# The first pair's plain units alternate between two weight chunks, and the first weight piece is handled slice by slice

**Profile.** One profiled execution on the slowest core, in us unless ns is written; L12 is line 12 of the kernel. 1 busy time (PEld: TensorE's weight loads), 2 busy tenths in 40 slices (PEclk: granted clock), 3 DMA queues, 4 the chain that ended last, 5 costly groups with the idle time before them and its releaser, 6 DMA issues.

```text
span 1353.1 us, 18323 instructions
## 1 busy us (share of the span) xinstructions
PE 1320.8 (98%) x5814; PEld 1088.1 (80%) x5814; DVE 1105.1 (82%) x899; ACT 589.6 (44%) x716; POOL 866.9 (64%) x568
## 2 busy tenths in 40 slices
PE   6989999999999999999999999999999999999996
PEld 5768888888888888888888888888888888888885
DVE  6998999659997599866998669985899759997554
ACT  3333445433554345542455333553345433454434
POOL 4764587637777377674786746776486754967453
PEclk9999999999999999999999999999999999999998
DMA  9949578865779567794777928789297792787303
GB/s 234 225 96 251 133 171 236 220 147 125 187 218 221 123 142 191 227 224 88 172 202 223 222 62 200 203 218 221 63 201 205 215 209 76 174 238 210 82 0 124
DMA packets 210403, 236.15 MB, mean 175 GB/s; under 512 B 30082, under 2 KB 193922, under 8 KB 210306
## 3 DMA queue, kind: packets, MB, share of 16 engines
q1 hardware_dynamic: 194850, 202.46, 63.4%
q10 hardware_dynamic: 15456, 32.52, 6.6%
HBM read 201.33 MB, written 33.55 MB: 174 GB/s over the span
## 4 chain that ended last, share of the span: by engine, by line
PE 91%; DVE 5%; DMA 1%; issue 1%; ACTq 1%; ACT 0%; POOL 0%; SPq 0%; DVEq 0%
PE psum L1092 16%; PE psum L1094 16%; PE psum L1101 16%; PE psum L1136 14%; PE psum L1128 14%; PE psum L1130 14%; DMA raw<-weight 1%; DVE wblk L426 1%; DVE x L541 1%; DVE xs L485 0%; DVE xs L426 0%; ACTq L770 0%; DVE ring_lo L508 0%; DVE xs L474 0%; POOL ring_lo L1029 0%
## 5 line engine op out<-in xcount | busy, mean ns | idle before, releaser
L1029 POOL TENSOR_TENSOR ring_lo<-wcl,ring_hi 128x512 fp32r<-128x512 f32 x248 | 356.6, 1463 | 375.9 <-ACT ring_hi L790 375.9
L1029 POOL TENSOR_TENSOR ring_lo<-wblk,ring_hi 128x512 fp32r<-128x512 f32 x264 | 435.7, 1677 | 91.1 <-ACT ring_hi L790 91.0
L1092 PE MATMUL psum<-ring_hi,xc_hi 128*128 128x512 f32 x1024 | 401.4, 392 | 12.9 <-ACT ring_hi L790 11.9
L790 ACT CAST ring_hi<-wblk 128x1024 fp32r<-128x1024 f32 x228 | 239.3, 1054 | 388.9 <-PE psum L1136 197.3
L1094 PE MATMUL psum<-ring_hi,xc_lo 128*128 128x512 f32 x1024 | 399.6, 390 | 0.0
L1128 PE MATMUL psum<-ring_hi,xs 128*128 128x512 f32 x888 | 347.7, 392 | 2.8 <-DVE x L541 2.8
L1130 PE MATMUL psum<-ring_hi,xs 128*128 128x512 f32 x888 | 346.6, 390 | 0.0
L1101 PE MATMUL psum<-ring_lo,xc_hi 128*128 128x512 f32 x1024 | 255.4, 389 | 0.0
L541 DVE TENSOR_TENSOR x<-psum,x 128x1024 f32<-128x1024 f32 x145 | 172.8, 1208 | 88.4 <-PE psum L1136 76.4
L790 ACT CAST ring_hi<-wcl 128x1024 fp32r<-128x1024 f32 x124 | 130.1, 1051 | 262.7 <-PE psum L1101 140.1
L1136 PE MATMUL psum<-ring_lo,xs 128*128 128x512 f32 x888 | 238.5, 391 | 3.7 <-POOL ring_lo L1029 1.8
(11 more groups left out here) (57 smaller groups left out, 613.9 us busy)
## 6 DMA issues: line engine op xcount, KB each, us to landing
raw<-weight SPq DMA_DIRECT2D x1008, 128.0 KB, 4.1
x<-x SPq DMA_DIRECT2D x32, 1024.0 KB, 6.1
raw<-x SPq DMA_DIRECT2D x248, 128.0 KB, 4.2
out<-x ACTq DMA_DIRECT2D x28, 1024.0 KB, 6.7
out<-x SPq DMA_DIRECT2D x6, 512.0 KB, 3.6
raw<-weight ACTq DMA_DIRECT2D x16, 128.0 KB, 8.5
raw<-x ACTq DMA_DIRECT2D x8, 128.0 KB, 7.0
out<-x SPq DMA_DIRECT2D x2, 384.0 KB, 3.2
```

The source lines that it names most:

```text
L790: nc.scalar.copy(ring_hi[:, g % RING, :], unit_source(n, u)).then_inc(hi_ready, 1)
L1029: last = nc.gpsimd.tensor_tensor(ring_lo[:, g % RING, half], unit_source(n, u)[:, half], ring_hi[:, g % RING, half].bitcast(F32), ALU.subt ...
L1092: nc.tensor.matmul(acc, xc_hi[:, 2 * w + k, rows], hi, start=first(t) and k == 0, stop=False, skip_group_check=True)
```

**Timings so far.**

| | before |
|---|---|
| median of 3 runs | 1355.78 us (1355.77 to 1356.08) |
| the profiled execution: time / span | 1354.97 / 1353.1 us |
| PE busy | 1320.8 us (98%) |
| DVE busy | 1105.1 us (82%) |
| POOL busy | 866.9 us (64%) |
| ACT busy | 589.6 us (44%) |
| DMA | 236.15 MB, mean 175 GB/s |
| chain that ended last | PE 91%, DVE 5%, DMA 1%, issue 1%, ACTq 1% |

**Task.**

```python
# x (8, 512, 2048) f32, weight (16, 2048, 2048) f32, ids (8,), lengths (8,), conv_w (1, 1, 5)
x = x + einsum('bsi,boi->bso', x, weight[ids])
y = (sum of x over the first length columns) / length         # one mean for each row (b, s)
x = x + x * sigmoid(conv1d(y, conv_w, pad=2))[:, :, None]
```

**Change tried.**

- The first pair's plain units run as C(0,0), C(0,1), C(1,0), C(1,1), C(0,2), C(0,3), C(1,2), C(1,3) instead of chunk 0 whole, then chunk 1 whole.
- The second chunk's four pieces of 128 rows by 8 slices become two pieces of 2 slices and two of 4 slices by half the rows, as chunk 0 already had. A run of a "first" piece is 256 bytes, of a "next" piece 512 bytes, of a whole-chunk piece 1 KB.
- The first weight piece is turned and rounded in two instructions of one slice each. TensorE multiplies the first slice before the second is rounded.
- ScalarE issues its halves of the later pieces in another order among its roundings.

```diff
-ORDER_FIRST = [("C", c, u) for c in range(2) for u in range(4)] + [...]
+ORDER_FIRST = [("C", c, 2 * h + u) for h in range(2) for c in range(2) for u in range(2)] + [...]

-    pieces = [("x first", 0), ("w first", 0), ("x first", 1), ("w first", 1),
-              ("x next", 0), ("x next", 1), ("w next", 0), ("w next", 1)]
-    pieces += [("w", 0, 1, 1, z) for z in range(ZS)]
+    pieces = [("x first", 0), ("w first", 0, 0), ("x first", 1), ("w first", 0, 1), ("w first", 1, 0), ("w first", 1, 1),
+              ("x next", 0), ("x next", 1), ("w next", 0, 0), ("w next", 0, 1), ("w next", 1, 0), ("w next", 1, 1)]

+            def turn_first_w(to):
+                s = PIECE[("w first", 0, 0)]
+                dve.wait_ge(raw_loaded[s], LOAD_INC)
+                loaded = raw[s][:, :, :].rearrange("p c i -> p (c i)").rearrange("p (c t i) -> p c t i", t=2, i=BLK)
+                for t in range(2):
+                    nc.vector.transpose(to[:, t].rearrange("p (c b) -> p c b", b=BLK), loaded[:, :, t]
+                                        ).then_inc(turned if t else first_turned, 1)

 # VectorE's order
             turn(("x first", 0), staged[:, 0:2, :])
             lo_plain_x(0, 0)
-            turn(("w first", 0), wcl[:, 0:2, :])
+            turn_first_w(plain_w[0][:, 0:2, :])
             prepare_band(range(2))
             turn(("x first", 1), staged[:, 2:4, :])
-            turn(("w first", 1), wcl[:, 2:4, :])
+            turn(("w first", 0, 1), plain_w[0][:, 2:4, :])
             lo_plain_x(0, 1)
+            for u in range(2):
+                turn(("w first", 1, u), plain_w[1][:, 2 * u:2 * u + 2, :])
             for h in range(2):
                 turn(("x next", h), staged[:, 4:8, h * HALF:(h + 1) * HALF])
             for h in range(2):
-                turn(("w next", h), wcl[:, 4:8, h * HALF:(h + 1) * HALF])
+                turn(("w next", 0, h), plain_w[0][:, 4:8, h * HALF:(h + 1) * HALF])
             lo_plain_x(0, 2)
             lo_plain_x(0, 3)
-            for z in range(ZS):
-                turn(("w", 0, 1, 1, z),
-                     wblk[:, 2:4].rearrange("p s j o -> p (s j) o")[:, :, z * P:(z + 1) * P])
+            for h in range(2):
+                turn(("w next", 1, h), plain_w[1][:, 4:8, h * HALF:(h + 1) * HALF])

+            def round_first_w():
+                act.wait_ge(first_turned, 1)
+                nc.scalar.copy(ring_hi[:, 0, :ROWS], wcl[:, 0, :]).then_inc(first_rounded, 1)
+                act.wait_ge(turned, turns("w first", 0, 0))
+                nc.scalar.copy(ring_hi[:, 0, ROWS:], wcl[:, 1, :]).then_inc(hi_ready, 1)

 # ScalarE's order
-            load_head(("w first", 0), first_w(0, adapter))
+            load_w_first(0, 0)
             load_head(("x first", 1), first_x(1))
             round_plain_x(0, 0)
-            load_head(("w first", 1), first_w(1, adapter))
+            load_w_first(0, 1)
+            round_first_w()
+            load_w_first(1, 0)
+            load_w_first(1, 1)
+            round_plain_x(0, 1)
+            round_w(0, ("C", 0, 1))
             for h in range(2):
                 load_head(("x next", h), next_x(h))
-            round_w(0, ("C", 0, 0))
-            load_head(("w next", 0), next_w(0, adapter))
-            load_head(("w next", 1), next_w(1, adapter))
-            round_plain_x(0, 1)
-            load_head_w(0)
-            round_w(0, ("C", 0, 1))
-            load_head_w(1)
-            load_head_w(2)
-            load_head_w(3)
+            load_w_next(0)
+            round_w(0, ("C", 1, 0))
+            round_w(0, ("C", 1, 1))
+            load_w_next(1)
             round_plain_x(0, 2)
             round_plain_x(0, 3)
-            round_w(0, ("C", 0, 2))
-            round_w(0, ("C", 0, 3))
-            for u in range(4):
-                round_w(0, ("C", 1, u))
+            for c in range(2):
+                for u in range(2, 4):
+                    round_w(0, ("C", c, u))

 # TensorE
+            def first_unit():
+                pe.wait_ge(first_rounded, 1)
+                pe.wait_ge(x_lo_dve, x_los_dve(0, ("u", 0)))
+                for k in range(2):
+                    hi = ring_hi[:, 0, k * ROWS:(k + 1) * ROWS]
+                    if k == 1:
+                        pe.wait_ge(hi_ready, 1)
+                    for t in range(ST):
+                        acc = psum[:, plain_at(0, 0, t), t % 2, :]
+                        rows = slice(t * P, (t + 1) * P)
+                        nc.tensor.matmul(acc, xc_hi[:, k, rows], hi, start=k == 0, stop=False, skip_group_check=True)
+                        nc.tensor.matmul(acc, xc_lo[:, k, rows], hi, start=False, stop=False, skip_group_check=True)
+                wait_lo(0, ("C", 0, 0))
...
-            for c in range(2):
-                for w in range(4):
-                    u = chunk_unit(0, c, w)
-                    plain(0, u, range(ST), lambda t: w == 0, w == 3 and c == 0).then_inc(unit_used, 1)
+            first_unit()
+            for _, c, w in ORDER_FIRST[1:8]:
+                u = chunk_unit(0, c, w)
+                plain(0, u, range(ST), lambda t: w == 0, w == 3 and c == 0).then_inc(unit_used, 1)
```

More of the change, by code:

```diff
@@ L36 @@
          ("P", 4, 0), ("P", 4, 1)]
-ORDER_FIRST = [("C", c, u) for c in range(2) for u in range(4)] + [("P", r, v) for r in (2, 1, 5, 6, 3, 7, 4) for v in range(2)]
+ORDER_FIRST = [("C", c, 2 * h + u) for h in range(2) for c in range(2) for u in range(2)] + [("P", r, v) for r in (2, 1, 5, 6, 3, 7, 4) for v in range(2)]
 ORDER_LAST = [("C", 0, 0), ("C", 0, 1), ("C", 0, 2), ("C", 0, 3), ("P", 2, 0), ("P", 2, 1),
@@ L211, in lora_gate_program @@
         turned = sem("turned")
+        first_turned = sem("first_turned")
+        first_rounded = sem("first_rounded")
         t_made = sem("t_made")
@@ L278, in first_x, with first_w, next_w @@
             return x_first[bass.ds(0, 1), 1][:, :, :, :, u * 2 * BLK:(u + 1) * 2 * BLK]
-        def first_w(u, adapter):
-            return w_first[bass.ds(adapter, 1), 0, 1][:, :, :, :, u * 2 * BLK:(u + 1) * 2 * BLK]
+        def first_w(c, u, adapter):
+            return w_first[bass.ds(adapter, 1), c, 1][:, :, :, :, u * 2 * BLK:(u + 1) * 2 * BLK]
         def next_x(h):
             return x_first[bass.ds(0, 1), 1][:, :, :, 8 * h:8 * (h + 1), 4 * BLK:8 * BLK]
-        def next_w(h, adapter):
-            return w_first[bass.ds(adapter, 1), 0, 1][:, :, :, 8 * h:8 * (h + 1), 4 * BLK:8 * BLK]
+        def next_w(c, h, adapter):
+            return w_first[bass.ds(adapter, 1), c, 1][:, :, :, 8 * h:8 * (h + 1), 4 * BLK:8 * BLK]
         @block.sync
@@ L323, in _ @@
             adapter = adapter_of(0)
-            load(("w first", 0), first_w(0, adapter))
+            load(("w first", 0, 0), first_w(0, 0, adapter))
             load(("x first", 1), first_x(1))
-            load(("w first", 1), first_w(1, adapter))
+            load(("w first", 0, 1), first_w(0, 1, adapter))
+            for u in range(2):
+                load(("w first", 1, u), first_w(1, u, adapter))
             for h in range(2):
                 load(("x next", h), next_x(h))
-            for h in range(2):
-                load(("w next", h), next_w(h, adapter))
-            for z in range(ZS):
-                load_w(0, 1, 1, z, adapter)
+            for c in range(2):
+                for h in range(2):
+                    load(("w next", c, h), next_w(c, h, adapter))
             for z in range(ZS):
@@ L642, in _ @@
             staged = xs32[:, 0:4].rearrange("p a j r -> p (a j r)").rearrange("p (k r) -> p k r", r=ROWS)
+            plain_w = (wcl, wblk[:, 2:4].rearrange("p s j o -> p (s j) o"))
             turn(("x first", 0), staged[:, 0:2, :])
             lo_plain_x(0, 0)
-            turn(("w first", 0), wcl[:, 0:2, :])
+            turn_first_w(plain_w[0][:, 0:2, :])
             prepare_band(range(2))
             turn(("x first", 1), staged[:, 2:4, :])
-            turn(("w first", 1), wcl[:, 2:4, :])
+            turn(("w first", 0, 1), plain_w[0][:, 2:4, :])
             lo_plain_x(0, 1)
+            for u in range(2):
+                turn(("w first", 1, u), plain_w[1][:, 2 * u:2 * u + 2, :])
             for h in range(2):
@@ L771, in load_head, with load_w_first, load_w_next @@
                                   ).then_inc(raw_loaded[s % RAWS], 16)
-            def load_head_w(z):
-                load_head(("w", 0, 1, 1, z), w_v[bass.ds(adapter, 1), 1, z, 1])
+            def load_w_first(c, u):
+                load_head(("w first", c, u), first_w(c, u, adapter))
+            def load_w_next(c):
+                for h in range(2):
+                    load_head(("w next", c, h), next_w(c, h, adapter))
             def round_w(n, u):
@@ L779, in round_w @@
                     act.wait_ge(unit_used, g - RING + 1)
-                if n == 0 and u[:2] == ("C", 0):
-                    act.wait_ge(turned, turns("w first", u[2]) if u[2] < 2 else turns("w next", 1))
+                if n == 0 and u[0] == "C":
```

(16 more changed lines are left out.)

**After the run.** Change in run time: +0.14%.

| | before | after |
|---|---|---|
| median | 1355.59 us (20 runs, 1354.39 to 1358.29) | 1358.05 us (20 runs, 1356.91 to 1360.03) |
| the profiled execution: time / span | 1354.97 / 1353.1 us | 1356.91 / 1355.1 us |
| PE busy | 1320.8 us | 1322.1 us |
| DVE busy | 1105.1 us | 1104.1 us |

The changed kernel takes 1.0014 times as long (95% interval 1.0008 to 1.0020): about 1.9 us more, small but clear; the plain difference of the two medians is 2.46 us. The profiled spans differ by 2.0 us. The changed kernel's profiled execution is the fastest of its 20.

A forecast was written before the change was run, and what follows sets the result against it. The prediction took VectorE's backlog in the first pair to set the end: 1355.8 − 2.1 (start, third unit) + 2.1 (longer waits for VectorE) + 0.7 (later transfers) = 1356.5 us, range 1353.2 to 1359.2 us.

The forecast's parts named there:

- TensorE begins about 1.1 us sooner: Start of the first pair: turning and rounding the first weight piece slice by slice drops half of each, about 1.1 us.
- a 1.05 us wait ahead of its third unit: TensorE's wait at 25.42 us should go, since four units now need only first pieces; 1.05 us.
- longer waits for VectorE between 60 and 90 us: First pair, 60 to 90 us: TensorE, arriving 2.1 us sooner, waits 2.1 us longer for VectorE, whose work is unchanged.
- added idle time: VectorE in the first pair: later transfers add 0 to 2 us of idle, most likely 0.7 us.
- worse case: First pair: late halves delay VectorE 2 us, lower TensorE clock adds some 1.5 us; near 1359.3 us; chance of slower 0.15.

**Why the prediction was right.**

The main cause of the slower time is VectorE's queue, which runs late in the first pair; a low clock of TensorE in the first pair's last block product adds to it. In every one of nine traces that product started 37.02 to 37.13 us after VectorE's first addition out of PSUM, while TensorE's first matmul lay anywhere from 10.07 to 13.58 us. The addition came at 63.87 us before, and at 64.59, 64.86 and 65.97 us in the three traces that are the changed kernel's up to there. In the two traces of the changed kernel itself the last product started 0.64 and 2.00 us later than before, and at the low clock it took 1.15 and 1.35 us longer. From the second pair's start to the end of the span it is 1246.2 us before and 1246.6 and 1246.7 us in these two, so nearly all of that delay reaches the end.

The times point the same way, with less force. Put alone into the kernel before, 0.7 us of extra VectorE work gave 1357.4 us against 1356.2 us (ratio 1.0001 to 1.0019), but in its trace the second pair started only 0.32 us later and most of a 3.4 us longer span arose further on. With part of VectorE's new idle time filled by its own work the changed kernel took 1356.4 us (0.9993 to 1.0011), against 1357.7 us without that on the same chip (1.0000 to 1.0019). The intervals overlap, so the traces carry this more than the medians do.

- *TensorE begins about 1.1 us sooner, and a 1.05 us wait ahead of its third unit goes.* Right: the first matmul came 1.42 us sooner, and the wait is gone. But in the profiled execution 0.37 us of the sooner start was left a few microseconds later (16.58 against 16.95 us), because twelve matmuls ran at the low clock there instead of six. In the second trace of the changed kernel it was eight, and 1.19 us was left.
- *That lead turns into longer waits for VectorE between 60 and 90 us.* Right in kind, but it is gone by 66 us: the product that needs VectorE's first addition starts 1.27 us behind it in both kernels. From 57 to 66 us TensorE's waits rose from 1.02 to 2.86 us; from 66 to 90 us they are 3.9 us in both. The wait ahead of the last product grew from 1.49 to 2.99 us for another reason: before, a stretch at half clock from 90 us on took up half of it. With VectorE delayed in the kernel before and no such stretch, it was 3.02 us.
- *VectorE's work stays the same, and its added idle time, 0.7 us in the likeliest case, moves the end.* That VectorE's queue moves the end was right; the 0.7 us came out by luck. At the first x block VectorE was 2.78 us behind: its waits for transfers and for ScalarE had grown from 10.4 to 12.1 us (the totals just below), and one addition took 1.64 us instead of 0.56 us. From there to the first addition out of PSUM the same operations took 2.06 us less, which left 0.72 us; why they did was not tested. In the second trace VectorE was 4.02 us behind at that block and 2.10 us at the addition.
- *A low clock behind the longer wait, about 1.5 us, only as a worse case.* It happened, in both traces of the changed kernel: the product behind the wait took 6.89 and 7.09 us instead of 5.7. The forecast of 1356.5 us left this term out of the likeliest case, and its sum for the worse one, 1359.3 us, lay just outside its own range. The profiled execution, with 1.15 us from the clock, took 1356.91 us; the median of 1358.05 us, 1.55 us above the forecast, belongs to executions that were not traced. With twelve unused matmuls filling the wait the product took 5.66 us, but unfilled waits of the same length were followed by the full clock in two of six traces, so the filling's effect is not shown.

The sum of the two profiled executions of the result, as measured: +0.64 us (VectorE's addition) + 1.15 us (low clock in the product) − 0.18 us (a wait for ScalarE that is gone) = 1.61 us at the start of the second pair. The closing convolutions start 1.51 us later than before; with their matmuls now at the low clock too, they end 0.4 us later again, which makes the 2.0 us of the span.

VectorE's waits up to 64 us (total us, times, longest), kernel before:

```profile
DVE xs L426 <- DMA raw<-x: 6.1, 3, 5.0
DVE wcl L426 <- DMA raw<-weight: 3.2, 3, 1.6
DVE xc_lo L467 <- ACT xc_hi L798: 1.1, 1, 1.1
```

changed kernel:

```profile
DVE xs L429 <- DMA raw<-x: 8.7, 3, 5.4
DVE wblk L429 <- DMA raw<-weight: 1.3, 2, 0.7
DVE xc_lo L479 <- ACT xc_hi L822: 1.1, 1, 1.1
DVE wcl L429 <- DMA raw<-weight: 1.0, 2, 0.7
```

Why VectorE waits more is argued, not shown. Before, it turned eight pieces as they landed and then had the x remainders of slices 4 to 7 to do; now ten pieces stand ahead of those remainders. With ScalarE's halves issued earlier the 3.09 us wait fell to 1.37 us, but a 1.80 us wait for a rounding took its place and the first addition stayed at 64.83 us. Whether the finer pieces by themselves land more slowly was not measured.

The size of the clock's part also stays open. With the first weight piece turned and rounded whole, VectorE's first addition came at 64.61 us as in the changed kernel's first trace, but the full clock followed the wait of 3.01 us: the second pair started 1.23 us sooner, and that execution took 1355.3 us against 1356.91 us. Yet the kernel's median was 1358.2 us, and filling the wait moved the median by some 0.65 us, within the uncertainty. Whether the change makes the low clock likelier there is not shown: the kernel before, as it stands, has one trace.

**What to carry to other kernels.**

Look for the engine whose queue runs in a fixed order without gaps up to the last wait, and measure a change by what it does to that queue: here 1.4 us won at TensorE's start bought nothing, and VectorE's first addition, 0.7 and 2.1 us later in two traces, took the first pair's last product with it. Read more than one trace of each kernel: two traces of the same one differed by 1.4 us in that addition. Where the pieces of a transfer are put in another order, look at which of that engine's work needs no transfer, and whether it still stands where the engine would wait. A wait of TensorE can cost more than the wait, if a low clock falls on work behind it that nothing absorbs: 1.15 and 1.35 us here, and nothing where another wait followed.

**What the runs showed of the hardware.**

- The same idle time of TensorE led to different clocks. Waits of 2.99 to 3.02 us ahead of the same product were followed by the full clock in two traces (5.66 and 5.67 us for the product) and by the low one, 1.2 of 2.4 GHz, in four (6.89 to 7.21 us); in two of the four the clock fell only about 1.3 us after the product's start. In the kernel before, a low stretch came soon behind a wait of 1.76 us. At the start of the changed kernel twelve matmuls ran at the low clock in one trace and eight in another. The Trainium skill, page "TensorE: Matmul & The Clock Gate", section "Part 1: The HAM clock gate", says that the number of matmuls at the low clock differs from run to run of one kernel; the twelve and eight here agree.
- A VectorE operation on two tiles took longer beside GpSimd. A 128x384 addition took 0.56 us where GpSimd was idle and 1.64 us at 10.97 us in the changed kernel, where GpSimd's subtraction had begun at 10.91 us. The Trainium skill, page "VectorE: DVE Perf Modes", section "Two Vector instructions with no wait between them", names a second SBUF read interface that VectorE shares with GpSimd; the numbers here fit that, and no run isolated it.
